# A fused decoder layer: two projections of its cross attention cut into single products, and given out anew between the turns of Q and of K

## The chip, the cores and the metric

The kernel runs on one core of a Trainium2 chip. The metric is the device time of one execution in microseconds, as the median of several runs.

## The reference, cut to what matters

A layer with three parts, each on a layer-normed x of 16 blocks of 128 tokens by 512 features: a linear attention, a cross attention, and a gated feed-forward network with 4-bit weights. The change lies in the cross attention:

```python
q = (x @ Wq).reshape(b, n, 32, 16)
k, v = split(ctx @ Wkv, 2)            # each reshaped to 32 heads of 16
q, k = rope(q, pos), rope(k, pos)
w = softmax(einsum('bqhd,bkhd->bhqk', q, k) / sqrt(16))
attn = einsum('bhqk,bkhd->bqhd', w, v).reshape(b, n, 512)
x = x + attn @ Wout + bout
```

## The kernel before

Each engine's order of work is written out by hand, with semaphores between the engines. The linear attention fills the first 870 us, the cross attention runs over the 16 blocks of 128 tokens, and the feed-forward part follows, its first pieces mixed with the last blocks of the cross attention (`tensor_tail`).

**Steps.** `tensor_step(pe, s, p)` is one step on TensorE. In step s four blocks are in work: block s+2 is projected (`project`), block s+1 is turned and gets its logits (`turn`), block s is exponentiated (`attend`), block s-1 is finished (`finish`). Steps 0 and 1 are written out, 2 to 11 run in a loop of two steps a pass, 12 and 13 are written out again, then comes the tail. All 14 steps project and turn; steps 1 to 13 finish a block.

**Products.** A float32 product is split into a high and a low part for accuracy: one tile of 128 of the contraction takes three matmuls (L50, L51, L52 in `matmul_split`: high by high, high by low, low by high) of 128x512. A projection of Q (`project_q`) or of the output (`project_out`) has four tiles, so twelve such products into the bank `ps_x`. Each has its own weight load.

**Turns.** The 32 heads of Q and of K are laid in 64-wide slots, and are turned (transposed) in four pieces, j or c = 0 to 3, by `turn_q` and `turn_k`: four transposes each (`turn_slots`, L861), all into the one bank `ps_s`. ACT copies the bank out (`copy_q_cols` L1054, `copy_k_cols` L1062). `turn_k` waits until Q's piece has been copied (`q_cols_done`), and the next `turn_q` until K's piece has (`k_cols_done`). Then `logits` of the piece (L877) waits for both and for `maxed`. What TensorE does between `turn_q` and `turn_k`, and between `turn_k` and what needs K's copy, is work that was put there: at piece 0 the turn of x and a projection of K, at piece 1 parts of `project_q`, at piece 2 a part of `project_v`, at piece 3 parts of `project_out`.

**Others in the step.** `turn_max` (L889) turns the row maxima of block s; ACT copies them, and SyncE places them with two transfers (`place_max`, L1394) into the rows of `q_cols` that the transposed logits (`logits_t`, L898) read. `turn_attn` (L927) turns the scaled heads that DVE has made (`scale_heads`, L1225). `add_output` (DVE, L1238) adds the output projection to x.

Of the kernel before, what the change touches and what calls it, by code (L numbers as in the profile page):

```python
# [32 lines left out]
def done(n):  # L33

    return START + 1 + n
# [96 lines left out]
def linear_attention(nc, block, sems, even, raw, x, stats, ident, ones, minus_half, x_dram, Wq, Wk, Wv, Wo, bo,  # L136
# [78 lines left out]
    attention = attention_after(weights_ready, kv_done, y_done, y_added)  # L215
# [160 lines left out]
    def _(pe):  # L376
# [119 lines left out]
        turn_o(TOTAL - 1, 1)  # L496
        attention.turn_ctx(pe, 1, 1)
        project_o(TOTAL - 2, 0, wo[1])
        attention.project_q(pe, 0, range(4))
        attention.project_k(pe, 1, 1)  # L500
        project_o(TOTAL - 1, 1, wo[1])

# [125 lines left out]
class CrossAttention:  # L628
# [179 lines left out]
            mm = pe.transpose(self.ps_x[:, k * P:(k + 1) * P], self.normed[:, k * P:(k + 1) * P], self.ident[:, :])  # L808
        mm.then_inc(self.x_turned, 1)

    def project_q(self, pe, m, tiles):
        if tiles[0] == 0:
            pe.wait_ge(self.x_lo, done(m))
        for k in tiles:
            mm = matmul_split(pe, self.ps_x[:, :], [c[:, k, :] for c in self.x_cols],
                              [w[:, k, :] for w in self.wq], k == 0, k == self.KT - 1)
        if k == self.KT - 1:
            mm.then_inc(self.q_done, 1)

    def turn_q(self, pe, m, p, j):  # L820
        pe.wait_ge(self.q_lo, done(m))
# [105 lines left out]
            mm = pe.transpose(self.ps_x[:, k * P:(k + 1) * P], rows[:, k * P:(k + 1) * P], self.ident[:, :])  # L927
        mm.then_inc(self.attn_turned, 1)

    def project_out(self, pe, n, tiles):  # L930
        if tiles[0] == 0:
            pe.wait_ge(self.attn_lo, done(n))
        for k in tiles:
            mm = matmul_split(pe, self.ps_x[:, :], [c[:, k, :] for c in self.attn_cols],
                              [w[:, k, :] for w in self.wo], k == 0, k == self.KT - 1)
        if k == self.KT - 1:
            mm.then_inc(self.out_done, 1)

    def stages(self, s):
# [5 lines left out]
    def tensor_step(self, pe, s, p):  # L945

        project, turn, attend, finish = self.stages(s)
        l, m, n, o = s + 2, s + 1, s - 1, 1 - p
        if attend:
            self.logits(pe, s, p, 3)  # L950
        if finish:
            self.logits_t(pe, n, o, 2)
            self.weigh_values(pe, n, o, 1)
        if turn:
            self.turn_q(pe, m, o, 0)
        if project:
            self.turn_x(pe, l)
        if project and not (isinstance(s, int) and s == 0):
            self.project_k(pe, l, p)
        if turn:  # L960
            self.turn_k(pe, m, o, 0)
        if finish:
            self.turn_out(pe, n, 0)

        if finish:
            self.logits_t(pe, n, o, 3)
        if turn:
            self.logits(pe, m, o, 0)
        if finish:
            self.weigh_values(pe, n, o, 2)  # L970
        if attend:
            self.turn_max(pe, s, turn)
        if project:
            self.project_q(pe, l, (0,))
        if turn:
            self.turn_q(pe, m, o, 1)
        if project:
            self.project_q(pe, l, (1,))
        if turn:
            self.turn_k(pe, m, o, 1)  # L980
        if project:
            self.project_q(pe, l, (2, 3))

        if turn:
            self.logits(pe, m, o, 1)
        if attend:
            self.logits_t(pe, s, p, 0)
        if finish:
            self.weigh_values(pe, n, o, 3)
        if turn:  # L990
            self.turn_q(pe, m, o, 2)
            self.project_v(pe, m, o, 0, project)
        if finish:
            self.turn_out(pe, n, 1)
        if turn:
            self.turn_k(pe, m, o, 2)
            self.project_v(pe, m, o, 1, project)
        if finish:
            self.turn_attn(pe, n, project)

        if attend:
            self.logits_t(pe, s, p, 1)
        if turn:
            self.logits(pe, m, o, 2)
        if attend:
            self.weigh_values(pe, s, p, 0)
        if turn:
            self.turn_q(pe, m, o, 3)
        if finish:
            self.project_out(pe, n, (0,))  # L1010
        if turn:
            self.turn_k(pe, m, o, 3)
        if finish:
            self.project_out(pe, n, (1, 2, 3))
        if self.context_next(s):
            self.turn_ctx(pe, l + 1, o)

# [490 lines left out]
    def tensor_head(self, pe):  # L1508

        pe.wait_ge(self.slots_set, 6)  # L1510
        pe.wait_ge(self.ident_made, 1)
        for j in range(2):
            self.turn_first(pe, "k", j)
        self.turn_x(pe, 1)
        for k in range(self.CT):
            self.project_v(pe, 0, 0, k, True)
        for j in range(2, 4):
            self.turn_first(pe, "k", j)
        self.turn_first(pe, "q", 0)
        pe.wait_ge(self.linear_y_added, done(self.linear_steps - 1))  # L1520
        self.turn_first(pe, "q", 1)
        self.project_q(pe, 1, range(4))
        for j in range(2, 4):
            self.turn_first(pe, "q", j)
        self.logits(pe, 0, 0, 0)
        self.turn_ctx(pe, 2, 0)
        self.logits(pe, 0, 0, 1)
        self.project_k(pe, 2, 0)
        self.logits(pe, 0, 0, 2)
# [27 lines left out]
    def tensor_tail(self, pe, ffn):  # L1557

        b = self.NB - 1
        a, z = b - 1, b - 2  # L1560
        self.logits(pe, a, 0, 3)
        self.logits_t(pe, z, 1, 2)
        self.weigh_values(pe, z, 1, 1)
        self.turn_last_q(pe, 0)
        self.turn_last_k(pe, 0)
        ffn.turn_scales(pe)
        self.turn_out(pe, z, 0)
        self.logits_t(pe, z, 1, 3)
        self.logits(pe, b, 1, 0)
        self.weigh_values(pe, z, 1, 2)  # L1570
        self.turn_max(pe, a, True)
        self.turn_last_q(pe, 1)
        self.turn_last_k(pe, 1)
        ffn.turn_x(pe, 0)
        self.logits(pe, b, 1, 1)
        self.weigh_values(pe, z, 1, 3)
        self.turn_last_q(pe, 2)
        pe.wait_ge(ffn.ln.lo_done, 1)
        self.project_v(pe, b, 1, 0, False)
        self.turn_last_k(pe, 2)  # L1580
        self.project_v(pe, b, 1, 1, False)
        self.turn_out(pe, z, 1)
        self.logits_t(pe, a, 0, 0)
        self.logits(pe, b, 1, 2)
        pe.wait_ge(self.k_cols_done, done(4 * b + 2))
        self.turn_attn(pe, z, False)
        self.turn_last_q(pe, 3)
        self.logits_t(pe, a, 0, 1)
        self.weigh_values(pe, a, 0, 0)
        self.project_out(pe, z, (0,))  # L1590
        self.turn_last_k(pe, 3)
        self.project_out(pe, z, (1,))
        ffn.turn_x(pe, 1)
        self.project_out(pe, z, (2, 3))

        ffn.turn_gate_up(pe, 0)
        self.logits(pe, b, 1, 3)
        self.logits_t(pe, a, 0, 2)
        self.weigh_values(pe, a, 0, 1)
        ffn.turn_x(pe, 2)  # L1600
        self.turn_out(pe, a, 0)
        ffn.turn_down(pe, 0)
        self.logits_t(pe, a, 0, 3)
        self.weigh_values(pe, a, 0, 2)
        self.turn_max(pe, b, False)
        ffn.turn_x(pe, 3)
        self.weigh_values(pe, a, 0, 3)
        self.turn_out(pe, a, 1)
        ffn.turn_gate_up(pe, 1)
        ffn.start_step(pe, 0)  # L1610
        for q in range(2):
            ffn.group(pe, 0, q)
        self.logits_t(pe, b, 1, 0)
        self.turn_attn(pe, a, False)
        ffn.group(pe, 0, 2)
        ffn.turn_down(pe, 1)
        self.logits_t(pe, b, 1, 1)
        self.weigh_values(pe, b, 1, 0)
        ffn.group(pe, 0, 3)
        self.project_out(pe, a, (0, 1))  # L1620
        self.logits_t(pe, b, 1, 2)
        self.weigh_values(pe, b, 1, 1)
        ffn.group(pe, 0, 4)
        ffn.turn_gate_up(pe, 2)
        self.project_out(pe, a, (2, 3))
        self.turn_out(pe, b, 0)
        ffn.group(pe, 0, 5)
        self.logits_t(pe, b, 1, 3)
        self.weigh_values(pe, b, 1, 2)
        ffn.group(pe, 0, 6)  # L1630
        ffn.turn_down(pe, 2)
        ffn.group(pe, 0, 7)
        self.weigh_values(pe, b, 1, 3)
        ffn.start_step(pe, 1)
        for q in range(3):
            ffn.group(pe, 1, q)
        self.turn_out(pe, b, 1)
        ffn.group(pe, 1, 3)
        ffn.turn_gate_up(pe, 3)
        self.turn_attn(pe, b, False)  # L1640
        for q in range(4, 6):
            ffn.group(pe, 1, q)
        self.project_out(pe, b, range(4))
        ffn.group(pe, 1, 6)
        ffn.turn_down(pe, 3)
        ffn.group(pe, 1, 7)
# [846 lines left out]
```

## Time and profile before

| | |
|---|---|
| time, median of 3 runs (lowest, highest) | 1555.79 us (1554.65, 1557.16) |
| the profiled execution's own time | 1555.24 us |
| its span | 1553.4 us |
| its granted TensorE clock, mean | 0.992 |
| TensorE busy, share of the span | 97% |
| weight loads busy, share | 80% |
| DVE, ACT, POOL busy, shares | 53%, 37%, 33% |

The span is that of the profiled instructions, so it is 1.8 us shorter than the same execution's time. PE is TensorE's matmuls and PEld its weight loads, which run beside the matmuls. Starts of matmuls are measured; their ends are modelled, and the durations of neighbouring ones overlap. So a distance between two starts says more than a duration.

### The profile page before, as it was taken

Reading aid. Unit: us, or ns where it says so; the run is one execution under the profiler, and the core shown is the slowest. Engines: PE = TensorE matmul, PEld = TensorE weight load, DVE = VectorE, ACT = ScalarE, POOL = GpSimd, SP = SyncE. Lnnn points to the kernel's source line nnn. Section 1 sums busy time; section 2 is a strip of 40 time slices with the busy share of each in tenths; the row PEclk is TensorE's granted clock in tenths of the full one; section 3 lists DMA queues with packets and bytes.
Section 4 is the critical chain, followed back from the end, with each engine's and each line's share of the span. In section 5 each row is a group of like instructions: output and inputs, shape, how many; then the busy total and the mean of one; then the engine's idle time right before and its main releaser. Section 6 shows DMA issues by size and latency. Waiting matters only on the chain.

```text
span 1553.4 us, 25719 instructions
## 1 busy us (share of the span) xinstructions
PE 1512.4 (97%) x9310; PEld 1243.5 (80%) x9310; DVE 829.5 (53%) x1782; ACT 570.7 (37%) x1096; POOL 512.8 (33%) x367
## 2 busy tenths in 40 slices
PE   7999999999999999999999989999999989999998
PEld 5888888888888888888888867777777667888886
DVE  5543343334333333333333786666666798676767
ACT  4331222122112212121121355556556656444453
POOL 2431204004004012040040354444434768364643
PEclk9999999999999999999999979999999999999999
DMA  5110100101001001001000100000000000000001
GB/s 170 55 55 1 55 1 1 55 0 55 1 2 55 1 1 55 2 1 62 0 1 1 41 10 9 9 5 8 8 5 10 13 11 4 1 1 28 15 13 55
DMA packets 35327, 34.00 MB, mean 22 GB/s; under 512 B 12163, under 2 KB 27538, under 8 KB 35222
## 3 DMA queue, kind: packets, MB, share of 16 engines
q1 hardware_dynamic: 35222, 32.60, 6.4%
q8 instruction: 67, 1.10, 0.3%
q14 instruction: 38, 0.31, 0.1%
HBM read 27.87 MB, written 4.19 MB: 21 GB/s over the span
## 4 chain that ended last, share of the span: by engine, by line
PE 92%; DVE 4%; issue 2%; DMA 1%; ACT 1%; POOL 0%; SPq 0%; DVEq 0%; ACTq 0%; POOLq 0%
PE c_ps_g L2148 9%; PE a_kv_ps L50 8%; PE a_kv_ps L52 8%; PE a_kv_ps L51 8%; PE c_ps_y L2164 7%; PE a_q_ps L50 4%; PE a_q_ps L52 4%; PE a_q_ps L51 4%; PE a_last_ps L50 4%; PE a_last_ps L52 4%; PE a_last_ps L51 4%; PE a_kvm_ps L406 4%; PE a_num_ps L415 4%; PE b_ps_s L861 3%; PE b_ps_l L877 2%; PE b_ps_x L50 2%
## 5 line engine op out<-in xcount | busy, mean ns | idle before, releaser
L538 DVE COPY a_kv_diag<-a_kvm_ps 64x130 f32<-64x130 f32 x256 | 74.4, 291 | 480.3 <-PE a_kvm_ps L406 478.5
L2241 DVE SCALAR_TENSOR_TENSOR c_acc<-c_ps_g,c_gu_s,c_acc 128x512 f32<-128x512 f32 x264 | 191.6, 748 | 65.3 <-ACT c_acc L2215 34.2
L313 ACT ACTIVATE a_k_rows<-a_kv_ps 128x256 f32<-128x256 f32 x128 | 49.0, 383 | 401.4 <-PE a_kv_ps L52 401.4
L276 POOL TENSOR_TENSOR a_odd<-raw,ones 128x1024 fp32r<-128x1024 f32 (+1 forms) x12 | 29.2, 2471 | 270.6 <-PE a_last_ps L52 270.6
L561 DVE TENSOR_TENSOR x<-x,a_last_ps 128x512 f32<-128x512 f32 x128 | 87.9, 687 | 32.8 <-PE a_last_ps L52 32.4
L328 ACT ACTIVATE a_q_cols<-a_q_ps 128x512 f32<-128x512 f32 x64 | 38.1, 598 | 177.8 <-PE a_q_ps L52 177.8
L50 PE MATMUL a_kv_ps<-even,a_h_colsh 128*128 128x512 f32 x256 | 103.2, 403 | 0.0
L52 PE MATMUL a_kv_ps<-even,a_h_colsl 128*128 128x512 f32 x256 | 101.9, 398 | 0.0
L2148 PE MATMUL c_ps_g<-even,c_w_gu 128*128 128x512 f32 x288 | 92.8, 406 | 9.0 <-DVE c_acc L2241 2.9
L51 PE MATMUL a_kv_ps<-even,a_h_colsh 128*128 128x512 f32 x256 | 101.5, 396 | 0.0
L50 PE MATMUL a_kv_ps<-a_odd,a_h_colsh 128*128 128x512 f32 x256 | 100.1, 391 | 0.0
L52 PE MATMUL a_kv_ps<-a_odd,a_h_colsl 128*128 128x512 f32 x256 | 100.0, 390 | 0.0
L51 PE MATMUL a_kv_ps<-a_odd,a_h_colsh 128*128 128x512 f32 x256 | 99.7, 389 | 0.0
L276 POOL TENSOR_TENSOR even<-raw,ones 128x1024 fp32r<-128x1024 f32 (+1 forms) x9 | 21.9, 2463 | 232.4 <-PE a_last_ps L52 232.4
L1327 POOL TENSOR_TENSOR raw<-raw,b_tables_now 128x512 f32<-128x512 f32 x31 | 41.9, 1352 | 153.5 <-DVE b_tables_now L1174 129.0
L2248 POOL TENSOR_TENSOR c_acc<-c_acc 128x512 f32<-128x512 f32 x43 | 55.6, 1293 | 97.6 <-ACT c_acc L2220 90.2
L406 PEld LDWEIGHTS a_kvm_ps<-a_v_rows,a_k_rows 128*128 128x128 f32 x512 | 76.7, 189 | 10.6
L1208 DVE TENSOR_REDUCE b_row_max<-b_ps_l 128x8 f32<-128x1024 f32 x64 | 77.9, 1218 | 9.4 <-PE b_ps_l L877 9.4
L2215 ACT ACTIVATE c_acc<-c_ps_g,c_gu_s 128x512 f32<-128x512 f32 x88 | 59.8, 687 | 57.5 <-PE c_ps_g L2148 57.2
L415 PE MATMUL a_num_ps<-a_kv_diag,a_q_cols 128*128 128x130 f32 x512 | 78.2, 275 | 0.3 <-issue 0.3
L406 PE MATMUL a_kvm_ps<-a_v_rows,a_k_rows 128*128 128x130 f32 x512 | 77.9, 274 | 0.0
L2148 PEld LDWEIGHTS c_ps_g<-even,c_w_gu 128*128 128x128 f32 x288 | 52.6, 192 | 22.3 <-issue 4.7
(399 smaller groups left out, 3981.8 us busy)
## 6 DMA issues: line engine op xcount, KB each, us to landing
raw<-in_L_attn_Wk SPq DMA_DIRECT2D x8, 512.0 KB, 4.7
raw<-in_L_attn_Wv SPq DMA_DIRECT2D x8, 512.0 KB, 6.2
raw<-in_L_attn_Wq SPq DMA_DIRECT2D x8, 512.0 KB, 3.7
raw<-in_L_attn_Wo SPq DMA_DIRECT2D x8, 512.0 KB, 7.0
x<-in_x SPq DMA_DIRECT2D x3, 1024.0 KB, 11.1
out_x<-x SPq DMA_DIRECT2D x3, 1024.0 KB, 4.4
normed<-in_ctx SPq DMA_DIRECT2D x16, 128.0 KB, 2.0
raw<-in_L_xattn_Wq SPq DMA_DIRECT2D x1, 1024.0 KB, 5.4
```

The costliest lines, as they stand in the source:

```text
L50: pe.matmul(out, stationary[0], moving[0], start=first, stop=False)
L51: pe.matmul(out, stationary[0], moving[1], start=False, stop=False)
L52: return pe.matmul(out, stationary[1], moving[0], start=False, stop=last)
L406: mm = pe.matmul(kvm_ps[:, j * 2 * AUG:(j + 1) * 2 * AUG], k_rows[p][:, j * P:(j + 1) * P], v_rows[p][:, 2 * j:2 * j + 2, :].rearrange("p ...
L415: mm = pe.matmul(num_ps[:, j * 2 * AUG:(j + 1) * 2 * AUG], q_cols[s // 4 % 2][:, j, s % 4 * P:(s % 4 + 1) * P], kv_diag[s % 2][:, j, :], s ...
L538: ins = dve.tensor_copy(kv_diag[p][at, :, AUG * e:AUG * (e + 1)], kvm_ps[at, 0:PAIRS * 2 * AUG].rearrange("p (j e) -> p j e", j=PAIRS) [:, ...
L561: dve.tensor_tensor(x[:, b, :], x[:, b, :], y_ps[:, :], ALU.add).then_inc(y_added, 1)
L1208: dve.tensor_reduce(self.row_max[:, :, 4 * c:4 * c + 4], self.ps_l[:, :, :].rearrange("p (r i) k -> p r i k", r=2), AX_X, ALU.max).then_in ...
L2148: mm = pe.matmul(self.psum("group", n, q), self.w_gu[c][:, a * self.KT + k, :], self.x_cols[tb % 2][s][:, k, :], start=s == 0, stop=s == 1)
L2164: mm = pe.matmul(self.ps_y[:, t, :], h[term // 2][:, t * P:(t + 1) * P], w[term % 2], start=c == 0 and term == 0, stop=c == self.C - 1 and ...
L2215: act.activation(self.acc[n % 2][:, a, :], self.psum("group", n, a), ACT.Copy, scale=self.gu_s[:, a, n % self.C, 0:1]).then_inc(self.first ...
L2241: dve.scalar_tensor_tensor(acc, self.psum("group", n, q), self.gu_s[:, a, n % self.C, k:k + 1], acc, ALU.mult, ALU.add).then_inc(self.summ ...
```

## The change

`project_q` and `project_out` no longer take a list of tiles but a range of the twelve products, and issue each by a new helper `product`. The order of the products is that of before. Where such a projection is given out in parts in `tensor_step`, the parts change:

- `project_q`: 3 products, `turn_q` of piece 1, then 5 (before 3), `turn_k` of piece 1, then 4 (before 6);
- `project_out`: `turn_q` of piece 3, then 5 (before 3), `turn_k` of piece 3, then 7 (before 9).

In the head, before the cross attention's first step, and in the tail the same products stand at the same places as before.

```diff
-    def project_q(self, pe, m, tiles):
-        if tiles[0] == 0:
+    def project_q(self, pe, m, products):
+        if products[0] == 0:
             pe.wait_ge(self.x_lo, done(m))
-        for k in tiles:
-            mm = matmul_split(pe, self.ps_x[:, :], [c[:, k, :] for c in self.x_cols],
-                              [w[:, k, :] for w in self.wq], k == 0, k == self.KT - 1)
-        if k == self.KT - 1:
+        for i in products:
+            mm = self.product(pe, self.ps_x[:, :], self.x_cols, self.wq, i)
+        if i == 3 * self.KT - 1:
             mm.then_inc(self.q_done, 1)
+
+    def product(self, pe, out, stationary, moving, i):
+
+        k, a, b = i // 3, (0, 0, 1)[i % 3], (0, 1, 0)[i % 3]
+        return pe.matmul(out, stationary[a][:, k, :], moving[b][:, k, :], start=i == 0, stop=i == 3 * self.KT - 1)
...
@@ tensor_step
         if project:
-            self.project_q(pe, l, (0,))
+            self.project_q(pe, l, range(0, 3))
         if turn:
             self.turn_q(pe, m, o, 1)
         if project:
-            self.project_q(pe, l, (1,))
+            self.project_q(pe, l, range(3, 8))
         if turn:
             self.turn_k(pe, m, o, 1)
         if project:
-            self.project_q(pe, l, (2, 3))
+            self.project_q(pe, l, range(8, 12))
...
         if turn:
             self.turn_q(pe, m, o, 3)
         if finish:
-            self.project_out(pe, n, (0,))
+            self.project_out(pe, n, range(0, 5))
         if turn:
             self.turn_k(pe, m, o, 3)
         if finish:
-            self.project_out(pe, n, (1, 2, 3))
+            self.project_out(pe, n, range(5, 12))
```

`project_out` is rewritten as `project_q` is.

## Rows read from the trace of the kernel before

**Rows 1.** Page, part 1: busy time, share, instructions.
```profile
PE 1512.4 (97%) x9310; PEld 1243.5 (80%) x9310; DVE 829.5 (53%) x1782; ACT 570.7 (37%) x1096; POOL 512.8 (33%) x367
```
**Rows 2.** Stretches: length, busy by engine, clock, DMA share, GB/s.
```profile
906.24:927.58 21.34, 19.78 (x182) 15.59 (x180) 17.33 (x31) 11.73 (x19) 11.36 (x8) 0.82 0.03 9
...
971.31:1158.83 187.52, 187.52 (x1940) 147.86 (x1936) 122.80 (x190) 113.49 (x190) 80.65 (x64) 1.00 0.03 7
...
1240.00:1260.00 20.00, 14.56 (x77) 11.01 (x76) 19.13 (x38) 12.40 (x14) 10.14 (x11) 0.96 0.07 11
1260.00:1280.00 20.00, 17.83 (x82) 13.21 (x80) 18.91 (x49) 10.98 (x14) 11.68 (x13) 0.87 0.07 11
```
**Rows 3.** Timeline, TensorE, a loop step, piece 1: start us, duration us.
```profile
1013.64 0.40 PE L52 MATMUL b_ps_x<-even,b_x_colsl 128*128 128x512 f32 x1
1013.88 0.45 PE L861 MATMUL b_ps_s<-b_ident_r,b_q_slots 128*128 128x128 f32 x4
1014.17 0.47 PE L50 MATMUL b_ps_x<-even,b_x_colsh 128*128 128x512 f32 x1
...
1014.70 0.40 PE L52 MATMUL b_ps_x<-even,b_x_colsl 128*128 128x512 f32 x1
1015.10 0.54 PE L861 MATMUL b_ps_s<-b_ident_r,b_k_slots 128*128 128x128 f32 x4
1015.47 0.47 PE L50 MATMUL b_ps_x<-even,b_x_colsh 128*128 128x512 f32 x1
...
1016.71 0.39 PE L52 MATMUL b_ps_x<-even,b_x_colsl 128*128 128x512 f32 x1
1017.03 0.67 PE L877 MATMUL b_ps_l<-b_k_cols,b_q_cols 64*128 64x128 f32 x8
```
**Rows 4.** Timeline, TensorE, the same step, piece 3.
```profile
1024.35 0.40 PE L52 MATMUL b_ps_x<-b_woh,b_attn_colsl 128*128 128x512 f32 x1
1024.67 0.54 PE L861 MATMUL b_ps_s<-b_ident_r,b_k_slots 128*128 128x128 f32 x4
1025.04 0.46 PE L50 MATMUL b_ps_x<-b_woh,b_attn_colsh 128*128 128x512 f32 x1
```
**Rows 5.** Timeline, ACT, the same step.
```profile
1014.45 0.60 ACT L1054 ACTIVATE b_q_cols<-b_ps_s 128x512 fp32r<-128x512 f32 x1 [0.79 <-PE b_ps_s L861]
1015.67 0.60 ACT L1062 ACTIVATE b_k_cols<-b_ps_s 128x512 fp32r<-128x512 f32 x1 [0.63 <-PE b_ps_s L861]
...
1024.51 1.02 ACT L1075 ACTIVATE b_more<-b_ps_t 128x1024 f32<-128x1024 f32 x1
```
**Rows 6.** Waits of the weight loads, 885 to 1200: us, times, longest.
```profile
PEld b_ps_s L861 <- ACT b_q_cols L1054: 7.9, 20, 0.4
```
**Rows 7.** Timeline, SyncE and TensorE: placing the maxima, loop and tail.
```profile
1013.68 1.29 SPq L1394 DMA_DIRECT2D b_q_cols<-b_max_cols  x2
...
1220.39 1.67 SPq L1394 DMA_DIRECT2D b_q_cols<-b_max_cols  x2
...
1223.76 0.66 PE L898 MATMUL b_ps_t<-b_q_cols,b_k_cols 64*128 64x128 f32 x8 [0.17 <-DMA b_q_cols<-b_max_cols]
```
**Rows 8.** Timeline, TensorE: step 1, then piece 1 of step 13.
```profile
937.85 0.66 PE L927 MATMUL b_ps_x<-ident,b_attn 128*128 128x128 f32 x4 [1.83 <-DVE b_attn L1225]
...
1181.42 0.40 PE L52 MATMUL b_ps_x<-even,b_x_colsl 128*128 128x512 f32 x1
1181.83 0.51 PE L861 MATMUL b_ps_s<-b_ident_r,b_k_slots 128*128 128x128 f32 x4
1182.17 0.47 PE L50 MATMUL b_ps_x<-even,b_x_colsh 128*128 128x512 f32 x1
```
**Rows 9.** Timeline, DVE, the tail's first addition.
```profile
1194.16 0.69 DVE L1238 TENSOR_TENSOR x<-x,b_ps_x 128x512 f32<-128x512 f32 x1 [1.75 <-PE b_ps_x L52]
```
**Rows 10.** Timeline, weight loads of rows 3's turns of Q and K.
```profile
1013.77 0.41 PEld L861 LDWEIGHTS b_ps_s<-b_ident_r,b_q_slots 128*128 128x128 f32 x4 [0.17 <-issue]
...
1015.10 0.40 PEld L861 LDWEIGHTS b_ps_s<-b_ident_r,b_k_slots 128*128 128x128 f32 x4 [0.43 <-ACT b_q_cols L1054]
```

More of the change, by code:

```diff
@@ L498, in _ @@
         project_o(TOTAL - 2, 0, wo[1])
-        attention.project_q(pe, 0, range(4))
+        attention.project_q(pe, 0, range(12))
         attention.project_k(pe, 1, 1)
@@ L928, in turn_attn, with project_out @@
         mm.then_inc(self.attn_turned, 1)
-    def project_out(self, pe, n, tiles):
-        if tiles[0] == 0:
+    def project_out(self, pe, n, products):
+        if products[0] == 0:
             pe.wait_ge(self.attn_lo, done(n))
[L933 to L936, printed above, removed]
+        for i in products:
+            mm = self.product(pe, self.ps_x[:, :], self.attn_cols, self.wo, i)
+        if i == 3 * self.KT - 1:
             mm.then_inc(self.out_done, 1)
@@ L1521, in tensor_head @@
         self.turn_first(pe, "q", 1)
-        self.project_q(pe, 1, range(4))
+        self.project_q(pe, 1, range(12))
         for j in range(2, 4):
@@ L1589, in tensor_tail @@
         self.weigh_values(pe, a, 0, 0)
-        self.project_out(pe, z, (0,))
+        self.project_out(pe, z, range(0, 3))
         self.turn_last_k(pe, 3)
-        self.project_out(pe, z, (1,))
+        self.project_out(pe, z, range(3, 6))
         ffn.turn_x(pe, 1)
-        self.project_out(pe, z, (2, 3))
+        self.project_out(pe, z, range(6, 12))
         ffn.turn_gate_up(pe, 0)
@@ L1619, in tensor_tail @@
         ffn.group(pe, 0, 3)
-        self.project_out(pe, a, (0, 1))
+        self.project_out(pe, a, range(0, 6))
         self.logits_t(pe, b, 1, 2)
@@ L1624, in tensor_tail @@
         ffn.turn_gate_up(pe, 2)
-        self.project_out(pe, a, (2, 3))
+        self.project_out(pe, a, range(6, 12))
         self.turn_out(pe, b, 0)
@@ L1642, in tensor_tail @@
             ffn.group(pe, 1, q)
-        self.project_out(pe, b, range(4))
+        self.project_out(pe, b, range(12))
         ffn.group(pe, 1, 6)
```

## Prediction

> **What bounds the kernel now.** I read the page first: TensorE is busy for 97% of the span [rows 1]. Then the stretches, cut at the starts of the turns of the maxima: nine steps of the cross-attention loop take 187.52 us, 20.84 us each, TensorE is counted busy for all of it at the full granted clock (1.00, the 2.4 GHz level), and DVE, ACT and POOL are at 65%, 61% and 43% [rows 2]. So the loop is bound by TensorE's own stream. But "busy" there can't be trusted, since the modelled ends of matmuls overlap: the reader has to look at the starts. They show two places in each loop step where the stream stalls although the page shows no idle time.
>
> The first lies between the turns of Q and of K, piece 1. A turn of Q that waits for nothing starts 0.24 us after the product ahead of it (1013.64 to 1013.88), and the next product starts 0.29 us later (1014.17): 0.53 us from product to product. The turn of K behind three products starts 0.40 us after the last product (1014.70 to 1015.10) and the next product 0.37 us later (1015.47): 0.77 us, so 0.24 us too much [rows 3]. The second is the same pair at piece 3, with three products of the output projection between: 0.32 + 0.37 = 0.69 us, 0.16 us too much [rows 4].
>
> Why it stalls: both turns write the one bank `ps_s`, and turn_k waits for ACT's copy of Q's columns. The copy starts 0.57 us after the turn of Q has started, takes 0.60 us, and the turn of K starts 0.05 us after its end (1013.88, 1014.45, 1015.05, 1015.10): a chain of 1.22 us [rows 3, 5]. The waits name that copy as what ended the idle time of the weight loads, 20 times [rows 6]. Their 7.9 us isn't the price, as weight loads have idle time between them anyway; the starts give the price.
>
> **The change, part by part.**
> *Projection of Q in steps 0 to 13 (14 places): 3 products, turn Q, 5 products, turn K, 4 products, logits.* Before it was 3, 3, 6. The products and their order, operands and weight loads are the same, twelve of each; no DMA moves, no other engine's queue is edited. Two products (0.24 us each) move from behind the turn of K to ahead of it. The new distance from the start of turn Q to that of turn K, if nothing waits: 0.29 for the turn, 0.53 for the first two products (1014.17 to 1014.70), 3 x 0.24 for the other three: 1.54 us, against the chain of 1.22 [rows 3, 5]. The wait is covered with 0.32 us to spare. Gain: 0.24 us at a loop place.
>
> What is late next? The logits of piece 1 wait for the copy of K's columns, and lose two of their covering products. Before, turn K to logits is 1015.10 to 1017.03, 1.93 us. Afterwards: turn 0.29, then four product starts, which is the six's 1.24 us (1015.47 to 1016.71) less 2 x 0.24 = 0.77 (rounded from 0.235 each), then the 0.32 us from the last product to the logits (1016.71 to 1017.03), 1.38 us in all [rows 3]. The copy of K starts 0.57 us after its turn and takes 0.60, like that of Q [rows 5], so the same chain of 1.22 us holds: 0.16 us to spare. Nothing else is queued in ACT between those two copies. If the cover failed, each 0.1 us of extra chain would cost 0.1 us a step.
>
> *Output projection in steps 1 to 13 (13 places): 5, turn K, 7 instead of 3, 9.* Same spare of 0.32 us ahead of turn K; behind it stand seven products and mostly a turn of the context, some 2 us, against a copy that in ACT's queue stands behind an exponential that ends at 1025.53 [rows 5]. With turn K at 1025.06 instead of 1024.67 [rows 4] the copy can start at 1025.63, 0.1 us later than that. Hidden. Gain: 0.16 us at a loop place.
>
> *What comes earlier with it.* The transposed logits behind piece 1's logits come 0.24 us earlier, and they wait for the two transfers that place the maxima. In the loop those are issued from 1013.68 on for 1.29 us, to 1014.97. At the one place where such a wait shows, in the tail, the issue ends at 1222.06 and the matmuls start at 1223.76, 1.70 us later [rows 7]. In the loop that would be 1016.67, and even the logits of piece 1, which stand ahead, begin only at 1016.79 then (1017.03 less 0.24). Hidden.
>
> *Unrolled steps.* At step 13 the price is 0.41 + 0.34 - 0.53 = 0.22 us, and I take the same for the other unrolled places (step 12, both, and step 1's output projection) [rows 8]. Step 1's Q projection: 0 us, because later in that step TensorE waits 1.83 us for DVE's scaled heads [rows 8], so whatever comes earlier is waited for there. Step 0: half of it runs at the low clock (0.82 granted over the step) [rows 2], where a product takes up to twice its 0.24 us and three of them cover the copy; I take 0, bounds 0 and 0.24.
>
> *Moved at no cost.* The tail and the head are cut at the same products as before. The tail's DVE queue starts with an addition that waits 1.75 us for TensorE's last output product of step 13 [rows 9], so everything behind it shifts with TensorE and keeps the gain.
>
> **The sum.** 10 loop steps x (0.24 + 0.16) = 4.0; steps 12 and 13, 4 x 0.22 = 0.88; step 1, 0.22: 5.1 us. The profiled execution took 1555.24 us with a span of 1553.4, the median of the runs is 1555.79. So span 1548.3, profiled time 1550.1, median **1550.7 us**, 0.33% faster.
>
> **One term that could be smaller.** Of each loop place's excess, 0.08 us lies behind the start of the turn (0.37 against 0.29). An unwaited turn has its weight load 0.11 us ahead of the first transpose (1013.77 against 1013.88), a waited one has both at 1015.10 [rows 3, 10]. I take it that the load comes ahead again when the wait is over 0.32 us early. If it doesn't, only the delay of the turn's start is won, 0.16 + 0.08 in a loop step and 0.17 at an unrolled place: 2.4 + 5 x 0.17 = 3.3 us. The Trainium skill (TensorE: Matmul & The Clock Gate, "Step-by-step: what each phase is for") says that TensorE's queue can pull a weight load ahead of matmuls that are still running. By that rule the whole 5.1 us come back; without it 3.3 us would. The trace agrees with the rule at the unwaited turn, 0.11 us.
>
> **Rivals.**
> 1. *The turn still starts its load late.* As worked out: 3.3 us, 1552.5. Against it: the turn of Q in rows 3 stands behind a wait long satisfied and has its load early. Chance 0.13.
> 2. *The stall moves to the logits.* If the chain from turn K to the logits is over 1.38 us instead of 1.22, the surplus is paid at each step. At 1.62 us piece 1 gives nothing back, and the sum is 5.1 - 12 x 0.24 = 2.2 us, 1553.6. From 1.80 us on (0.58 us more than the rows show) the kernel is slower; at 2.0 us by 12 x 0.20 = 2.4 us, 1558.2. For it: the spare is only 0.16 us. Against it: the same copy on an idle ACT takes 1.22 us at Q. Chance 0.10, of which 0.03 beyond the point where it is slower.
> 3. *The clock in the tail.* Between 1240 and 1280 the granted clock is 0.96 and 0.87, which is 1.6 + 5.2 = 6.8 us at the 1.2 GHz level, after stalls of TensorE on DVE; this costs up to 3.4 us [rows 2]. The change moves that stretch 5 us earlier. If the time at the low level came out half as long or half as long again, the result would be 1.7 us either way: 1549.0 or 1552.4. The Trainium skill (TensorE: Matmul & The Clock Gate, "What's actually happening") says that the activity monitor runs free of the kernel's start. By that rule the length of such a stretch would vary between executions of one kernel too; one profile can't show it. Chance 0.07 each way.
>
> **How the numbers follow.** Forecast 0.63, rivals 0.13, 0.10, 0.14. The forecast alone reaches from 1549.5 to 1551.9: 1 us of spread of the runs shown, 0.24 us of step 0, rounding of the rows (0.01 us at 25 places). With rivals 1 and 3 and most of what is left of 2, 1548.7 to 1553.2. What a measurement of this kernel can tell from no change is about 0.2%, 3.1 us: the time must be under 1552.7 to count as faster. Forecast, the faster half of rival 3, and most of rivals 1 and 3's other half lie there: faster 0.82, the same 0.15, slower 0.03.
>
> **What would show it.** In the changed kernel's timeline of TensorE: turn K 0.24 us behind the fifth product, and the next product 0.29 us later, at both places; logits of piece 1 0.32 us behind the last product; a step of 20.44 us; no weight load of the turn that ends its idle time on the copy of Q. It is wrong if the turn still takes 0.37, if the logits start over 0.32 us behind their product, if a new wait stands ahead of the transposed logits, or if the steps are shorter but the tail gives the time back.

## The result, and the profile after

The changed kernel takes 1552.29 us (median of 20 runs, 1548.43 to 1556.59), the kernel before, run beside it, 1557.36 (20 runs, 1553.99 to 1561.81). The ratio is 0.997, 95% interval 0.9959 to 0.998: 0.3% faster, 4.7 us, in an interval of 3.1 to 6.4 us. The two medians are 5.1 us apart, which is what was forecast. The median itself, 1552.29 us, lies in the range given (1548.7 to 1553.2), though above the forecast's 1550.7: the 20 runs of the kernel before have a median 1.6 us above the three that the forecast started from. In a later session the same kernel gave 0.9967 (0.9953 to 0.9981). One execution of the kernel before took 5302.52 us at a mean granted clock of 0.27, and one of the kernel `bank` below 2453.76 us at 0.56; these two slow runs are in no ratio here.

The profiled execution of the changed kernel doesn't show the gain: it took 1555.53 us with a span of 1553.6, against 1555.24 and 1553.4 before. So the first question is where the steps became shorter and where the time went, the more so as "the steps are shorter but the tail gives the time back" was among the prediction's own signs of being wrong. The starts of the turn of the maxima cut both traces alike. Before:

```profile
906.24 0.37 PE L889 MATMUL b_ps_s<-b_ident_r,b_max_turn 128*128 128x128 f32 x1
927.58 0.28 PE L889 MATMUL b_ps_s<-b_ident_r,b_max_turn 128*128 128x128 f32 x1
950.48 0.28 PE L889 MATMUL b_ps_s<-b_ident_r,b_max_turn 128*128 128x128 f32 x1
1179.70 0.28 PE L889 MATMUL b_ps_s<-b_ident_r,b_max_turn 128*128 128x128 f32 x1
1219.48 0.28 PE L889 MATMUL b_ps_s<-b_ident_r,b_max_turn 128*128 128x128 f32 x1
```

After (all lines behind the new helper are 3 or 4 higher):

```profile
907.15 0.37 PE L893 MATMUL b_ps_s<-b_ident_r,b_max_turn 128*128 128x128 f32 x1
928.69 0.28 PE L893 MATMUL b_ps_s<-b_ident_r,b_max_turn 128*128 128x128 f32 x1
954.38 0.28 PE L893 MATMUL b_ps_s<-b_ident_r,b_max_turn 128*128 128x128 f32 x1
1179.13 0.28 PE L893 MATMUL b_ps_s<-b_ident_r,b_max_turn 128*128 128x128 f32 x1
1221.72 0.28 PE L893 MATMUL b_ps_s<-b_ident_r,b_max_turn 128*128 128x128 f32 x1
```

| stretch, from turn of the maxima to the next named | before | after | difference |
|---|---|---|---|
| start of the span to step 0 | 906.24 | 907.15 | +0.91 |
| step 0 | 21.34 | 21.54 | +0.20 |
| step 1 | 22.90 | 25.69 | +2.79 |
| steps 2 to 12, eleven steps | 229.22 | 224.75 | -4.47 |
| step 13 and the start of the tail | 39.78 | 42.59 | +2.81 |
| rest of the span | 333.92 | 331.88 | -2.04 |

The eleven steps give back 4.47 us where the forecast's terms for them (ten loop steps and step 12) are 4.0 + 0.44. The two stretches that are 2.8 us longer each are those in which the changed kernel's execution had TensorE partly at its lower clock of 1.2 GHz, and the execution before did not. The stretches of the profile say so (length; PE, PEld, DVE, ACT, POOL busy; granted clock; DMA share; GB/s). Before:

```profile
927.58:950.48 22.90, 21.05 (x220) 16.39 (x216) 15.74 (x32) 12.65 (x22) 12.33 (x9) 1.00 0.04 9
1180.00:1220.00 40.00, 37.74 (x432) 29.69 (x431) 28.49 (x57) 23.91 (x40) 30.09 (x22) 1.00 0.08 14
```

After, with the loop first:

```profile
973.00:1160.00 187.00, 187.00 (x1979) 151.32 (x1978) 125.36 (x194) 116.64 (x193) 83.98 (x65) 1.00 0.03 7
928.69:954.38 25.69, 23.64 (x219) 18.76 (x215) 15.84 (x32) 12.75 (x22) 11.82 (x9) 0.87 0.03 8
1180.00:1220.00 40.00, 38.44 (x400) 30.69 (x399) 24.92 (x53) 22.78 (x37) 27.01 (x19) 0.87 0.09 14
```

The rest of the span is 2.04 us shorter, and there the clock stood the other way round: from 1240 to 1280 the mean granted clock was 0.91 before and 0.96 after, so about half as much time at the lower level.

In the loop the clock is full in both kernels and every step takes 20.42 to 20.45 us, before 20.83 or 20.84 us. This is piece 1 of one loop step of TensorE after the change (start, duration), the answer to [rows 3]:

```profile
1016.34 0.39 PE L822 MATMUL b_ps_x<-even,b_x_colsl 128*128 128x512 f32 x1
1016.57 0.45 PE L865 MATMUL b_ps_s<-b_ident_r,b_q_slots 128*128 128x128 f32 x4
1016.86 0.70 PE L822 MATMUL b_ps_x<-even,b_x_colsh 128*128 128x512 f32 x2
1017.40 0.40 PE L822 MATMUL b_ps_x<-even,b_x_colsl 128*128 128x512 f32 x1
1017.64 0.63 PE L822 MATMUL b_ps_x<-even,b_x_colsh 128*128 128x512 f32 x2
1018.11 0.46 PE L865 MATMUL b_ps_s<-b_ident_r,b_k_slots 128*128 128x128 f32 x4
1018.40 0.47 PE L822 MATMUL b_ps_x<-even,b_x_colsl 128*128 128x512 f32 x1
...
1019.17 0.39 PE L822 MATMUL b_ps_x<-even,b_x_colsl 128*128 128x512 f32 x1
1019.49 0.66 PE L881 MATMUL b_ps_l<-b_k_cols,b_q_cols 64*128 64x128 f32 x8
```

The turn of Q to the turn of K is 1.54 us (1016.57 to 1018.11), the turn is followed by a product at 0.29 (1018.40), the turn of K to the logits is 1.38 (1019.49), and these stand 0.32 us behind their last product. Piece 3, the answer to [rows 4], shows 0.23 and 0.28 us where 0.32 and 0.37 were:

```profile
1027.27 0.39 PE L822 MATMUL b_ps_x<-b_wol,b_attn_colsh 128*128 128x512 f32 x1
1027.50 0.45 PE L865 MATMUL b_ps_s<-b_ident_r,b_k_slots 128*128 128x128 f32 x4
1027.78 0.47 PE L822 MATMUL b_ps_x<-b_woh,b_attn_colsl 128*128 128x512 f32 x1
```

ACT's two copies and the weight loads of the two turns, the answers to [rows 5] and [rows 10]:

```profile
1017.14 0.60 ACT L1057 ACTIVATE b_q_cols<-b_ps_s 128x512 fp32r<-128x512 f32 x1 [0.79 <-PE b_ps_s L865]
...
1018.60 0.60 ACT L1065 ACTIVATE b_k_cols<-b_ps_s 128x512 fp32r<-128x512 f32 x1 [0.86 <-PE b_ps_s L865]
```
```profile
1016.47 0.41 PEld L865 LDWEIGHTS b_ps_s<-b_ident_r,b_q_slots 128*128 128x128 f32 x4 [0.17 <-issue]
...
1017.87 0.55 PEld L865 LDWEIGHTS b_ps_s<-b_ident_r,b_k_slots 128*128 128x128 f32 x4
```

The copy of Q ends at 1017.74, 0.37 us ahead of the turn of K, which waited for it before the change, and the turn of K has its weight load 0.24 us ahead of its first transpose. The wait of [rows 6] is gone from the list of waits.

One thing is new in this profile. At the start of the tail TensorE turns the scales of the feed-forward weights, and here it waits for their transfer (TensorE, then the first and the last transfer that SyncE issues for it):

```profile
1195.85 0.55 PE L2089 MATMUL c_ps_g<-c_ident,c_acc 4*128 4x4 f16 x16 [0.34 <-DMA c_acc<-in_L_ffn_down_scales]
```
```profile
1191.42 0.82 SPq L1998 DMA_DIRECT2D c_packed<-in_L_ffn_gate_up_packed  x2
...
1193.54 0.29 SPq L1989 DMA_DIRECT2D c_acc<-in_L_ffn_down_scales  x1
```

The profile before has no wait there, although its last issue stood nearer to the use, 1.33 us from its end to TensorE's start against 2.02 us after the change:

```profile
1194.94 0.30 SPq L1986 DMA_DIRECT2D c_acc<-in_L_ffn_down_scales  x1
...
1196.57 0.55 PE L2086 MATMUL c_ps_g<-c_ident,c_acc 4*128 4x4 f16 x16
```

### The profile page after: what moved, and what is told of

The parts are those of the page before. It is cut to its first block, busy times and chain, and to the rows that moved or that the text cites. A ratio compares the mean times of both kernels' runs of the same rounds, so it can differ in the third digit from the quotient of the medians.

```text
span 1553.6 us, 25719 instructions
## 1 busy us (share of the span) xinstructions
PE 1513.2 (97%) x9310; PEld 1249.5 (80%) x9310; DVE 827.3 (53%) x1782; ACT 572.5 (37%) x1096; POOL 513.9 (33%) x367
## 4 chain that ended last, share of the span: by engine, by line
PE 92%; DVE 4%; issue 2%; DMA 1%; ACT 1%; POOL 0%; SPq 0%; DVEq 0%; ACTq 0%; POOLq 0%
PE c_ps_g L2151 9%; PE a_kv_ps L50 8%; PE a_kv_ps L52 8%; PE a_kv_ps L51 8%; PE c_ps_y L2167 7%; PE b_ps_x L822 5%; PE a_q_ps L50 4%; PE a_q_ps L51 4%; PE a_q_ps L52 4%; PE a_last_ps L50 4%; PE a_last_ps L52 4%; PE a_last_ps L51 4%; PE a_kvm_ps L406 4%; PE a_num_ps L415 4%; PE b_ps_s L865 3%; PE b_ps_l L881 2%
```

## The experiments

**One part alone.** Two kernels, each with one of the two projections cut anew:

```diff
 q_only:   project_out: range(0, 3), turn_k, range(3, 12)    (project_q as changed)
 out_only: project_q: range(3, 6), turn_k, range(6, 12)      (project_out as changed)
```

> Only the projection of Q is cut 3, 5, 4; the output projection stays 3, 9. Theory (each place stalls on the copy of Q's columns, for itself, and five products cover it): the loop step is 20.84 - 0.24 = 20.60 us; piece 1 shows 0.24 and 0.29 us around the turn of K, piece 3 still 0.32 and 0.37. Time: 10 x 0.24 + 2 x 0.22 = 2.8 us less than before. Rival (the places aren't independent: what one gives, the other loses): the step stays at 20.84 us or takes the 20.43 of the full change.

> Only the output projection is cut 5, 7; the projection of Q stays 3, 3, 6. Theory: the loop step is 20.84 - 0.16 = 20.68 us, piece 3 shows 0.24 and 0.29 us around the turn of K, piece 1 still 0.40 and 0.37. Time: 1.6 + 3 x 0.22 = 2.3 us less than before. Rival as for the other half: the step stays at 20.84 or takes 20.43 us.

Measured: loop steps of 20.59 to 20.61 us for the projection of Q alone (expected 20.60) and of 20.66 to 20.70 for the output projection alone (20.68). The two gains add up to that of the change, so the places are independent. In time: 0.9981 (0.997 to 0.9993) for the projection of Q, and for the output projection 0.9994 (0.9979 to 1.0008), which alone can't be told from no change and holds the expected 0.9985.

**How many products.** Four, six and two between the turns:

```diff
 four: project_q: 3, turn_q, 4, turn_k, 5    project_out: turn_q, 4, turn_k, 8
 six:  project_q: 3, turn_q, 6, turn_k, 3    project_out: turn_q, 6, turn_k, 6
 two:  project_q: 3, turn_q, 2, turn_k, 7    project_out: turn_q, 2, turn_k, 10
```

> Four products ahead of both turns of K instead of five (3, 4, 5 and 4, 8). Without a stall the turn of K would start 1.54 - 0.24 = 1.30 us after the turn of Q, the chain over the copy takes 1.22: 0.08 us to spare. Theory (the price is the stall of the turn's start, and what goes with it): the step is the full change's 20.43 us, the product behind the turn follows at 0.29 us. Rival (the weight load comes ahead of the turn only when the wait is over earlier than 0.08 us ahead): the turn starts without a stall, but the next product follows at up to 0.37 us, and the step is up to 20.43 + 2 x 0.08 = 20.59 us.

> Six products ahead of both turns of K (3, 6, 3 and 6, 6). Theory: nothing more is won ahead of the turn of K, and behind it the cover to the logits of piece 1 is 1.38 - 0.24 = 1.14 us against the chain of 1.22 over the copy of K's columns, so the logits start some 0.08 us late: step 20.51 us. Rival A (that chain is shorter than that of Q, or the logits hide it): 20.43 us. Rival B (the spare of 0.16 us behind five products isn't there in full, as the logits need their wait over earlier): 20.6 us or more. The output projection gives no sign either way, with six products behind its turn of K.

> Two products ahead of both turns of K (3, 2, 7 and 2, 10), one less than before the change. Theory (the turn of K can't start earlier than 1.22 us after the turn of Q, so each product taken from between them is paid in full): 0.235 us more at each of the two places, a loop step of 20.84 + 0.47 = 21.31 us; time up by 10 x 0.47 + 5 x 0.235 = 5.9 us or a little more (step 1's Q is hidden by the wait for DVE). Rival (the queue hides part of the stall, so that price and cover aren't one to one): under 21.2 us a step.

Four products do as well as five: steps of 20.42 to 20.44 us, ratio 0.9968 (0.9953 to 0.9982). The turn and the product behind it stand at 0.24 and 0.30 us. The copy of Q ends at 1015.49, 0.13 us ahead of the turn, and that is enough: the weight load still waits for it, but starts 0.08 us ahead of the turn, and nothing is lost:

```profile
1015.54 0.40 PEld L865 LDWEIGHTS b_ps_s<-b_ident_r,b_k_slots 128*128 128x128 f32 x4 [0.20 <-ACT b_q_cols L1057]
```
```profile
1015.38 0.40 PE L822 MATMUL b_ps_x<-even,b_x_colsh 128*128 128x512 f32 x1
1015.62 0.46 PE L865 MATMUL b_ps_s<-b_ident_r,b_k_slots 128*128 128x128 f32 x4
1015.92 0.46 PE L822 MATMUL b_ps_x<-even,b_x_colsh 128*128 128x512 f32 x1
```

Six products: steps of 20.46 to 20.48 us, 0.04 us more than with five, where 0.08 was expected; ratio 0.9975 (0.9961 to 0.9988). The stall has appeared ahead of the logits, 0.36 us behind their last product instead of 0.32, and 1.20 us behind the turn of K (ACT's copy of K, then TensorE):

```profile
1018.04 0.60 ACT L1065 ACTIVATE b_k_cols<-b_ps_s 128x512 fp32r<-128x512 f32 x1 [1.09 <-PE b_ps_s L865]
```
```profile
1017.54 0.46 PE L865 MATMUL b_ps_s<-b_ident_r,b_k_slots 128*128 128x128 f32 x4
...
1018.38 0.40 PE L822 MATMUL b_ps_x<-even,b_x_colsl 128*128 128x512 f32 x1
1018.74 0.66 PE L881 MATMUL b_ps_l<-b_k_cols,b_q_cols 64*128 64x128 f32 x8
```

Two products: steps of 21.29 to 21.31 us (expected 21.31), ratio 1.0043 (1.003 to 1.0057). A product taken from between the turns is paid in full:

```profile
1015.66 0.70 PE L822 MATMUL b_ps_x<-even,b_x_colsh 128*128 128x512 f32 x2
1016.59 0.54 PE L865 MATMUL b_ps_s<-b_ident_r,b_k_slots 128*128 128x128 f32 x4 [0.23 <-ACT b_q_cols L1057]
1016.96 0.47 PE L822 MATMUL b_ps_x<-even,b_x_colsl 128*128 128x512 f32 x1
```

Here the profile shows idle time at last, but 0.23 us of it, while from the first of the two products to the one behind the turn there are 1.30 us. Without a stall these are 0.30 + 0.24 + 0.29 = 0.83: the place loses 0.47 us, twice what is shown.

**Another bank.** The stall's cause, taken away with three products as before:

```diff
 turn_k:      if j == 1: wait for k_copied(m + 1), not for q_cols_done; write ps_c, not ps_s
 copy_k_cols: read ps_c for j == 1
 project_q 3, 3, 6 and project_out 3, 9
```

> Both projections are cut as before the change (3, 3, 6 and 3, 9), but the turn of K of piece 1 writes the bank that the projection of K has left free, and no longer waits for the copy of Q's columns. Theory (the stall is the wait for the one bank, not the order or the number of products): piece 1 loses its stall with three products only, 0.24 and 0.29 us around the turn of K; the step is 20.60 us, the time 2.8 us less than before. Rival (the extra time at the turn of K is a cost of changing from products to transposes and back): the step stays at 20.84 us.

Measured: steps of 20.58 to 20.60 us, the projection of Q's whole gain, with three products and no stall:

```profile
1017.42 0.40 PE L822 MATMUL b_ps_x<-even,b_x_colsl 128*128 128x512 f32 x1
1017.66 0.46 PE L868 MATMUL b_ps_c<-b_ident_r,b_k_slots 128*128 128x128 f32 x4
1017.95 0.70 PE L822 MATMUL b_ps_x<-even,b_x_colsh 128*128 128x512 f32 x2
```

So it is the wait for the one bank, neither the number of products nor the change between products and transposes. In time 0.9991 (0.998 to 1.0003), short of the expected 0.9982 but with it in the interval. The Trainium skill (Perfetto Trace Analysis, "Optimization Strategy") says that the same gap, repeating on the engine that should be saturated, can mean too little room for the next tile; these rows agree, 0.24 us a step.

**The clock and step 1.** The changed kernel's first profile was 2.8 us longer in step 1. There, in both kernels, DVE's last statistics of x delay the copy of the tables for GpSimd's rotation of K, and so everything behind it on DVE, up to the scaled heads for which TensorE waits 1.83 us [rows 8]. DVE before:

```profile
926.70 1.87 DVE L1778 BATCH_NORM_STATS2 stats<-x 128x6 f32<-128x512 f32 x3
...
929.23 0.17 DVE L1174 COPY b_tables_now<-tables 128x32 f32<-128x32 f32 x1
...
933.65 0.70 DVE L1197 CAST b_k_slots<-raw 128x1024 fp32r<-128x1024 f32 x1 [2.53 <-POOL raw L1332]
```

TensorE after the change, with the wait grown by the 0.22 us that step 1's projection of Q gained, and then at half the speed (eight matmuls over 0.92 us, to 940.93; in [rows 3]'s step they take 0.50):

```profile
938.97 1.11 PE L931 MATMUL b_ps_x<-ident,b_attn 128*128 128x128 f32 x4 [2.05 <-DVE b_attn L1228]
940.01 1.11 PE L902 MATMUL b_ps_t<-b_q_cols,b_k_cols 64*128 64x128 f32 x8
940.93 1.05 PE L881 MATMUL b_ps_l<-b_k_cols,b_q_cols 64*128 64x128 f32 x8
```

One edit was run on this, and the two kernels once more:

```diff
 stats_late, in vector_step, step 1:
-        if second: (behind scale_heads(n, 0))
-            self.row_statistics(dve, 13, 16)
-            self.variances(dve, 3)
+        the same, at the end of the step
 after_again, before_again: the two kernels unchanged
```

> The changed kernel, with DVE's last row statistics and variances of step 1 (blocks 13 to 15) moved to the end of that step. Theory on step 1 (TensorE's wait of 2.05 us for the scaled heads comes from DVE's statistics, which hold back the table copy, GpSimd's rotation of K and so the heads; the granted clock then falls in some executions): the wait is gone or under 0.3 us, step 1 takes about 20.8 us instead of 22.7 without and 25.6 with the low clock, no low clock follows in it, and the time is 2 us less than the changed kernel's, or 3.5 us less as a mean if half of its executions have the low clock there. Rival A (the wait has another source, such as the rotation itself): step 1 stays at 22.7 us or more. Rival B (the clock falls there whatever TensorE did before): low clock in step 1 without the wait. The loop step stays at 20.43 us in all of these.

> The changed kernel itself once more, for a second profile. Theory (its first profiled execution is as long as that of before only because of the clock's stretches at the low level, which differ from execution to execution): the loop step is again 20.43 us, the number and places of the low stretches differ from the first profile's, and the median is 4 to 6 us under before's. Rival (the change itself brings low clock in step 1 and at the start of the tail, which takes back part of the gain): the same two extra stretches again, and a median under 4 us below before's.

> The kernel before once more, for a second profile. Theory: loop step 20.84 us again, and low-clock stretches at places that differ from the first profile's, among them one or both of those that only the changed kernel's profile showed (step 1, start of the tail). Rival (they come from the change): neither.

The late statistics take the wait away: step 1 takes 20.48 us at the full clock, and the time is 0.9932 of before's (0.9909 to 0.9955), 1547.08 us. That is 6.2 us below after_again of the same session (1553.31 us), where 2 to 3.5 us were expected; the two profiles are 6.4 us apart, of which 3.6 us lie in step 1 and 2.6 us in step 0 and from step 13 to the start of the tail, where after_again had more of the low clock. after_again gave 0.9967 (0.9953 to 0.9981), 20.43 us a step. But both of the low stretches of the first profile stood in it again, as the rival had it, if shorter; only its second condition, a gain under 4 us, didn't hold. before_again gave 20.84 us a step, with the low clock in step 1 and not at the start of the tail. So the low clock in step 1 comes without the change too; for the one at the start of the tail the rival stood open.

**The scales.** SyncE issues the transfers of the feed-forward weights and scales when the turn of K of step 13's piece 3 is done. The change moved that turn two products later, nearer to the use of the scales. (DVE's and GpSimd's first feed-forward work waits for the same turn.) The next kernel issues the scales first; the last two have both edits, on the changed kernel and on the one before:

```diff
 scales_first, in first_loads:
-        self.load_packed(sp, 0)
         (the three transfers of the scales)
+        self.load_packed(sp, 0)
         self.load_packed(sp, 1)
 both_after = after + stats_late + scales_first;  both_before = before + the same
```

> The changed kernel, with SyncE issuing the three transfers of the feed-forward scales ahead of the first packed weights instead of behind them, some 1.3 us earlier. Both wait for the turn of K of step 13's piece 3, which the change moved 0.47 us nearer to the scales' use. Theory: the wait of 0.34 and 0.44 us for the scales at the start of the tail, seen in both profiles of the changed kernel, is gone, and no low clock follows it; the time is 0.4 us less by the wait, and up to 3 to 5 us less in executions that had the low clock there. Rival A (the low clock at the start of the tail doesn't hang on that wait): it still comes between 1190 and 1200. Rival B (the packed weights are late now): a new wait of DVE's bit cutting for them.

> The changed kernel with both edits, the late statistics of step 1 and the scales first. Theory: step 1 at 20.5 us, loop steps 20.43 us, no wait for the scales, no low clock between 925 and 1235; median 0.7 to 0.9% under that of before, the fastest kernel of this study. Rival: the two edits don't add up and it is no faster than the one with the late statistics alone (0.68% under before).

> The kernel before (3, 3, 6 and 3, 9) with the same two edits, so that the change can be weighed with less of the clock's scatter. Theory: loop steps of 20.84 us, step 1 at 20.9 us, and against the changed kernel with the same edits the forecast's 5.1 us, plus 0.22 us as step 1's wait no longer swallows its part: 5.3 us or 0.34%. Rival (the change pays for its gain in the clock or in the tail, outside the loop): a difference under 3 us.

scales_first: no wait for the scales and no low clock in step 13 and the tail's start; ratio 0.9963 (0.9951 to 0.9976), which can't be told from the changed kernel's 0.997. both_after: 1546.72 us (1544.77 to 1547.29), 0.9925 (0.9911 to 0.9938), the fastest of the study, though not told apart from stats_late alone. both_before: 1551.55 us (1549.91 to 1552.72), 0.996 (0.9946 to 0.9973), step 1 in 20.90 us. The pair gives the change's worth with the least scatter: 4.8 us between the medians of five runs each (5.3 expected), and no run of one lies within the range of the other.

What all fourteen profiles show of the two places outside the loop:

| kernel | loop step | step 1 | wait for the scales | clock, 1180 to 1220 |
|---|---|---|---|---|
| before | 20.84 | 22.90 | none | 1.00 |
| before_again | 20.84 | 24.14 | 0.27 | 1.00 |
| after | 20.43 | 25.69 | 0.34 | 0.87 |
| after_again | 20.43 | 24.12 | 0.44 | 0.91 |
| q_only | 20.60 | 25.55 | none | 1.00 |
| out_only | 20.67 | 22.70 | 0.6 | 0.87 |
| four | 20.43 | 22.72 | none | 1.00 |
| six | 20.47 | 25.73 | 0.3 | 0.87 |
| two | 21.30 | 23.17 | none | 1.00 |
| bank | 20.59 | 25.67 | 0.9 | 0.87 |
| scales_first | 20.43 | 22.72 | none | 1.00 |
| stats_late | 20.44 | 20.48 | 0.7 | 1.00 |
| both_after | 20.43 | 20.50 | none | 1.00 |
| both_before | 20.83 | 20.90 | none | 1.00 |

Step 1 took 22.7 to 23.2 us in five of the eleven profiles that have the long wait there, and 24.1 to 25.7 in six; in the three without the wait it took 20.5 to 20.9. The low clock at the start of the tail stands in five of the seven profiles with a wait for the scales and in none of the seven without. It goes with the wait; that the wait, of under 1 us, brings it isn't shown, as two have the one without the other.

Whether the change makes wait and low clock there more frequent stays open as well. Where the turn of K stands later than before and the scales are not issued first (after, after_again, out_only, four, six, stats_late), the wait stands in five of six profiles and the low clock in four; where it doesn't stand later (before, before_again, q_only, two, bank), in two and one of five. The mean granted clock leans the same way: 0.9895 over 32 executions of the changed kernel, 0.9907 over 73 of the one before, and 0.9887 over the 12 of out_only, whose time fell short of what its steps gained.

## Why the prediction was right, and where it missed

**The stall and its price: right.** The turn of K waits for the copy out of the bank that it shares with the turn of Q (bank shows it by taking the bank away), each place for itself (q_only and out_only), 0.24 and 0.16 us a loop step. The step was to be 20.44 and is 20.43 us. It is the steps that show this: the interval of the time, 3.1 to 6.4 us, would hold rival 1's 3.3 us as well as the forecast's 5.1.

**The term of the weight load: right.** The 0.08 us behind the start of the turn came back with five products, and with four as well, so rival 1 falls. The Trainium skill (TensorE: Matmul & The Clock Gate, "Step-by-step: what each phase is for") says that a weight load can be pulled ahead of running matmuls; the trace agrees, 0.24 us ahead where a waiting turn had it at 0.

**What is late next: right, with a spare that was a little larger.** The chain over the copy of K is 1.20 us, not 1.22, as six shows. Its parts aren't those of Q's chain: the copy starts 0.50 us after its turn and not 0.57, and the logits start 0.10 us behind its end (1018.64 to 1018.74) and not 0.05. That the sum came out so near is in part luck. Rival 2 is real but begins at six products and costs 0.04 us there.

**Step 1's projection of Q gives nothing: right.** The wait behind it grew from 1.83 to 2.05 us. No gain shows in step 0 either: it took 21.24 us at the least with three products there (both_before) and 21.27 with more (four), and up to 22.6 with either. The reason given for it had a slip: a granted clock of 0.82 over the step is 7.7 of its 21.34 us at the lower level, over a third and not half. Which cause holds there wasn't tested.

**"Moved at no cost": it holds without a wait, and the wait was overlooked.** The prediction had the tail's DVE queue shift with TensorE, but a turn was moved, and its semaphore is also what SyncE waits for ahead of the feed-forward loads. From that turn to the first use of the scales there were 5.12 us before without a wait, and 4.91 after with 0.34 us of waiting (1190.94 to 1195.85). Where neither wait nor low clock came (four, both_after, scales_first), step 13 and the start of the tail took 39.3 to 39.4 us against 39.8 before, so the gain was kept. Where it came, the wait cost 0.3 to 0.9 us. It isn't shown that the change brings it: both profiles of the changed kernel have it, 0.34 and 0.44 us, but one of before's two has 0.27, and bank, whose turn of K there is where it was, waits 0.94. From the end of the last issue to TensorE's start there were 1.38 us with a wait (after_again), 3.08 with a wait (bank) and 1.33 without (before), so the time that the transfers take varies by more than the two products, 0.47 us, that the turn was moved.

**The clock: the rival was at the wrong place.** Rival 3 looked for scatter at 1240 to 1280, by up to 1.7 us. It exists there: in the changed kernel's first profile the time at the lower level was about half of before's, which is the rival's own case. But the larger part sits in step 1 and at the start of the tail, 1.2 to 3 us each where it strikes, and that is why the two first profiles are equally long although eleven steps are 4.5 us shorter. Time and clock of single executions go together as well: the kernel before took 1559.1 us in the mean of 28 executions at a granted clock of 0.989, and 1555.0 in 13 at 0.993. The Trainium skill (TensorE: Matmul & The Clock Gate, "What's actually happening") says that the activity monitor runs free of the kernel's start; by that rule the same code can meet it differently in each execution. The trace agrees: the kernel before took 22.90 us in step 1 in one profile and 24.14 in the other.

## What to carry to other kernels

Look for stalls in the distances between starts, not in idle time: before the change the loop's TensorE was busy for 100%, no wait of its matmuls was listed there, only one of the weight loads, and 2% of each step was lost. Between two users of one bank put just the work that covers the copy between them (here four or five products of 0.24 us against 1.2 us), count what the next consumer loses by it, and look for every engine that waits for a semaphore of the thing that moves. When a forecast is a few us in 1500, weigh single steps in the profile, since the whole profiled execution may hide them.

## What the runs showed of the hardware beyond that

A semaphore wait that was met 0.13 us before its turn came cost TensorE nothing (four). One that was met late cost the delay and 0.08 to 0.09 us more behind it, where the weight loads no longer came ahead. TensorE's wait in step 1, of 1.6 to 2.1 us, was followed by the low clock in six of eleven profiles, which cost 1.2 to 3 us on top, and in the three profiles without the wait the low clock didn't come there. With that one wait taken away the changed kernel took 0.4% less again, more than the change under study gave.
